# Taking the last row off two weight matrices on GpSimd instead of on TensorE

**Profile.** The page is one execution under the profiler, slowest core; times in us unless marked ns, Lnnn a source line. Parts: engine busy times, 40 slices in busy tenths (PEclk is TensorE's granted clock), DMA queues, the critical chain, the costliest instruction groups (busy, mean ns, idle before and its releaser), DMA issues. The chain is left out here.

```text
span 359.0 us, 7656 instructions
## 1 busy us (share of the span) xinstructions
PE 339.1 (94%) x2271; PEld 243.0 (68%) x2271; DVE 287.4 (80%) x691; ACT 268.8 (75%) x476; POOL 241.8 (67%) x252
## 2 busy tenths in 40 slices
PE   5999999999999999999999999999999989997753
PEld 4776667775888578875788477865788458754533
DVE  5877399769987899869887899779986898579665
ACT  6976786668976898679876898679868897658322
POOL 2481469926976678946976677856975479826833
PEclk9999999999999999999999999999999999999996
DMA  7500190009300580009200670019100750066001
GB/s 259 144 3 1 46 231 22 1 6 222 73 0 3 124 204 0 3 18 229 79 0 0 146 179 0 0 42 238 47 3 4 171 123 4 2 160 136 3 1 58
DMA packets 26752, 26.79 MB, mean 75 GB/s; under 512 B 3553, under 2 KB 18017, under 8 KB 26722
## 3 DMA queue, kind: packets, MB, share of 16 engines
q1 hardware_dynamic: 26048, 26.03, 30.1%
q10 hardware_dynamic: 674, 0.40, 0.4%
HBM read 24.06 MB, written 2.36 MB: 74 GB/s over the span
## 5 line engine op out<-in xcount | busy, mean ns | idle before, releaser
L1632 POOL TENSOR_TENSOR k_lo<-k,k_hi 128x512 fp32r<-128x512 f32 x64 | 88.0, 1399 | 28.1 <-ACT k_hi L801 27.9
L1638 POOL TENSOR_TENSOR o_lo<-gate_out,o_hi 128x512 fp32r<-128x512 f32 x64 | 86.3, 1377 | 13.0 <-ACT o_hi L834 13.0
L809 ACT ACTIVATE e<-bank,minus 128x512 f32<-128x512 f32 x64 | 43.5, 686 | 22.7 <-PE bank L280 21.8
L1253 DVE TENSOR_TENSOR gate_out<-gate_out,z 128x512 f32<-128x512 f32 x64 | 54.5, 888 | 0.5 <-DMA z<-z_all 0.2
L278 PE MATMUL bank<-xt_hi,whi 128*128 128x512 f32 x128 | 53.7, 419 | 0.0
L1215 DVE SCALAR_TENSOR_TENSOR q<-e,bank 128x512 f32<-128x512 f32 x64 | 43.5, 682 | 12.5 <-ACT e L809 11.7
L820 ACT ACTIVATE gate_out<-bank,bias 128x512 f32<-128x512 f32 x64 | 42.1, 689 | 13.9 <-PE bank L280 13.5
L280 PE MATMUL bank<-xt_hi,wlo 128*128 128x512 f32 x128 | 50.7, 396 | 0.0
L279 PE MATMUL bank<-xt_lo,whi 128*128 128x512 f32 x128 | 50.6, 396 | 0.0
L795 ACT ACTIVATE e<-bank,minus 128x512 f32<-128x512 f32 x64 | 42.3, 684 | 8.7 <-PE bank L280 8.5
L1209 DVE SCALAR_TENSOR_TENSOR k<-e,bank 128x512 f32<-128x512 f32 x64 | 42.6, 684 | 3.5 <-ACT e L795 3.0
(11 more groups left out here) (124 smaller groups left out, 688.4 us busy)
## 6 DMA issues: line engine op xcount, KB each, us to landing
z<-z_all SPq DMA_DIRECT2D x64, 256.0 KB, 5.4
x_res<-in_L_attn_x_dram SPq DMA_DIRECT2D x8, 256.0 KB, 7.1
x_in<-in_L_attn_x_dram SPq DMA_DIRECT2D x7, 256.0 KB, 6.9
out_dram<-y_out SPq DMA_DIRECT2D x6, 256.0 KB, 6.9
tail<-in_L_attn_Wk_dram SPq DMA_DIRECT2D x1, 512.0 KB, 4.8
tail<-in_L_attn_Wq_dram SPq DMA_DIRECT2D x1, 512.0 KB, 5.8
tail<-in_L_attn_Wg_dram SPq DMA_DIRECT2D x1, 512.0 KB, 6.6
tail<-in_L_attn_Wv_dram SPq DMA_DIRECT2D x1, 512.0 KB, 7.4
```

The lines of the kernel that those rows point to most:

```text
L809: act.activation(e[:, c % RING, :], ybank[c % 2][:, :], ACT.Exp, bias=minus1[:, 0:1]).then_inc(eq_ready, 1)
L1253: dve.tensor_tensor(o[:, c, :], th[:, c, :], z[:, c, :], ALU.mult).then_inc(o_ready, 1)
L1632: pool.tensor_tensor(k_lo[:, i % RING, :], k[:, i % RING, :], k_hi[:, i % RING, :].bitcast(F32), ALU.subtract).then_inc(klo_ready, 1)
L1638: pool.tensor_tensor(o_lo[:, c % RING, :], o[:, c, :], o_hi[:, c % RING, :].bitcast(F32), ALU.subtract).then_inc(olo_ready, 1)
```

**Timings so far.**

| | before |
|---|---|
| median of 3 runs | 365.99 us |
| lowest, highest | 362.26, 366.86 us |
| profiled execution, its own time | 360.85 us |
| its span in the trace | 359.0 us |
| granted clock, mean | 0.99 |
| TensorE products, busy | 339.1 us (94%) |
| VectorE busy | 287.4 us (80%) |
| ScalarE busy | 268.8 us (75%) |
| GpSimd busy | 241.8 us (67%) |
| TensorE busy, 11 to 23 us | 11.98 of 12.00 us |
| GpSimd busy, 11 to 23 us | 8.68 of 12.00 us |

**Computes.**

```python
x = x + _layernorm(attn(_layernorm(x)))
x = x + _layernorm(ffn(_layernorm(x)))
# attn
q, k = elu(x @ Wq) + 1, elu(x @ Wk) + 1
v, g = x @ Wv, sigmoid(x @ Wg + bg)
kv = einsum('bhnd,bhne->bhde', k, v)
z = 1 / clip(einsum('bhnd,bhd->bhn', q, k.sum(-2)), 1e-6)
out = (einsum('bhnd,bhde->bhne', q * 64 ** -0.5, kv) * z[..., None] * g) @ Wo
# ffn: xr, xk mix x with the row before it
out = sigmoid(xr @ W_r) * (square(relu(xk @ W_k)) @ W_v)
```

**Modification.** The centring of the gate's (g) and v's weights moves from TensorE to GpSimd. The last row of each is set on all 128 partitions by a transfer of its own, into `z`, which is empty then; GpSimd subtracts it from the raw weights in place. ScalarE and VectorE read the centred weights from SBUF instead of PSUM. The order of work is also rearranged on all engines, in the first batch, in the loop and at the end.

```diff
+        row_of = {n: z[:, 2 * i:2 * i + 2, :].rearrange("p s n -> p (s n)") for i, n in enumerate("gv")}
 ...
             for n, w in zip("kqgv", (Wk, Wq, Wg, Wv)):
+                if n in "gv":
+                    sp.dma_start(row_of[n], w[C - 1:C, :].to_broadcast([P, HD])).then_inc(ld_row[n], 16)
                 sp.dma_start(w_f[n], w).then_inc(ld_w[n], 16)
 ...
+            def less_last_row(n, half):
+                pool.wait_ge(ld_w[n], 16)
+                pool.wait_ge(ld_row[n], 16)
+                w = w_f[n][0:C - 1, HALF * half:HALF * half + HALF]
+                pool.tensor_tensor(w, w, row_of[n][0:C - 1, HALF * half:HALF * half + HALF],
+                                   ALU.subtract).then_inc(less_row[n], 1)
 ...
             def round_w(n, half):
-                act.wait_ge(w_cent, 2 * i + half + 1)
-                src = wbank[n][half][0:C - 1, :]
+                if n in "gv":
+                    act.wait_ge(less_row[n], half + 1)
+                    src = w_f[n][0:C - 1, HALF * half:HALF * half + HALF]
+                else:
+                    act.wait_ge(w_cent, 2 * i + half + 1)
+                    src = wbank[n][half][0:C - 1, :]
 ...
@@ GpSimd, first
                 rsqrt_x0(1)
+                less_last_row("g", 0)
+                less_last_row("g", 1)
                 split_x(0)
+                less_last_row("v", 0)
                 rest_k(0, 0)
                 rest_k(0, 1)
                 rest_k(0, 2)
+                coefficients()
                 rest_k(0, 3)
                 rest_k(0, 4)
+                less_last_row("v", 1)
                 rest_k(0, 5)
 ...
@@ TensorE, first
                 project_k(0, 0, 3)
-                centre("g", 0)
                 project_k(0, 0, 4)
-                centre("g", 1)
 ...
-                centre("v", 0)
 ...
-                centre("v", 1)
 ...
                 project_g(0, 0, 0)
                 project_g(0, 0, 1)
-                project_g(0, 0, 2)
-                denominators(0)

             def body(b, par, two):
+                denominators(b - 1)
+                project_g(b - 1, 1 - par, 2)
                 project_g(b - 1, 1 - par, 3)
                 project_g(b - 1, 1 - par, 4)
+                transpose_x(b)
                 project_g(b - 1, 1 - par, 5)
-                transpose_x(b)
 ...
                 project_out(b - 1, 0)
-                project_out(b - 1, 1)
                 project_q(b, par, 4)
                 if two:
                     tail_r(b - 2)
+                project_out(b - 1, 1)
                 ktv(b, 0)
                 ktv(b, 1)
+                project_q(b, par, 5)
                 project_out(b - 1, 2)
                 project_out(b - 1, 3)
+                project_q(b, par, 6)
```

More of the change, by code:

```diff
@@ L152, in sandwich @@
         calm_ready, xn_ones = sem("calm_ready"), sem("xn_ones")
+        ld_row, less_row = {n: sem(f"ld_row{n}") for n in "gv"}, {n: sem(f"less_row{n}") for n in "gv"}
         w_cent, prev_zero = sem("w_cent"), sem("prev_zero")
@@ L243, in spread_z @@
                 need(sp, z_out, b, 16 * NT, 16 * NT)
+                if isinstance(b, int) and b == 0:
+                    for n in "gv":
+                        sp.wait_ge(less_row[n], 2)
                 for i in range(QUADS):
@@ L292, in centre @@
                 pe.wait_ge(ld_w[n], 16)
-                if n in "gv":
-                    pe.wait_ge(w_lo_ready, {"g": 1, "v": 5}[n] + half)
                 if n == "q":
@@ L307, in transpose_wm @@
                 pe.wait_ge(ld_mix, 80)
-                pe.wait_ge(wv_ready, 2)
+                pe.wait_ge(w_lo_ready, 2)
                 for n in range(3):
@@ L542, in first @@
                 centre("q", 1)
+                transpose_x0(1)
                 project_k(0, 0, 0)
@@ L546, in first @@
                 project_k(0, 0, 3)
-                centre("g", 0)
                 project_k(0, 0, 4)
-                centre("g", 1)
                 project_k(0, 0, 5)
                 project_k(0, 0, 6)
+                add_ktx(0, 0)
+                add_ktx(0, 1)
                 project_k(0, 0, 7)
-                add_ktx(0, 0)
-                centre("v", 0)
-                add_ktx(0, 1)
                 add_ktx(0, 2)
-                add_ktx(0, 3)
-                centre("v", 1)
                 project_q(0, 0, 0)
                 project_q(0, 0, 1)
+                add_ktx(0, 3)
                 add_ktx(0, 4)
-                add_ktx(0, 5)
                 project_q(0, 0, 2)
                 project_q(0, 0, 3)
-                add_ktx(0, 6)
+                add_ktx(0, 5)
                 project_q(0, 0, 4)
                 project_q(0, 0, 5)
-                transpose_wm()
+                add_ktx(0, 6)
                 add_ktx(0, 7)
@@ L645, in final @@
                 numerators(B - 2, 0, ybank[2:4])
+                numerators(B - 2, 1, (dbank, sbank), other=True)
                 project_k(B - 1, 1, 0)
                 project_k(B - 1, 1, 1)
-                numerators(B - 2, 1, (dbank, sbank), other=True)
                 project_k(B - 1, 1, 2)
+                numerators(B - 2, 2, ybank[2:4])
+                numerators(B - 2, 3, (dbank, sbank), other=True)
                 project_k(B - 1, 1, 3)
-                numerators(B - 2, 2, ybank[2:4])
                 project_k(B - 1, 1, 4)
-                numerators(B - 2, 3, (dbank, sbank), other=True)
                 project_k(B - 1, 1, 5)
+                tail_x2(B - 3)
                 add_ktx(B - 1, 0)
-                tail_x2(B - 3)
-                add_ktx(B - 1, 1)
                 project_k(B - 1, 1, 6)
                 project_k(B - 1, 1, 7)
+                add_ktx(B - 1, 1)
                 add_ktx(B - 1, 2)
@@ L662, in final @@
                 project_q(B - 1, 1, 0)
-                tail_k(B - 3)
[L664 to L668, removed]
+                project_out(B - 2, 0)
+                project_q(B - 1, 1, 1)
+                add_ktx(B - 1, 4)
+                project_q(B - 1, 1, 2)
+                project_out(B - 2, 1)
+                project_out(B - 2, 2)
+                tail_k(B - 3)
                 add_ktx(B - 1, 5)
@@ L671, in final @@
                 project_q(B - 1, 1, 4)
+                add_ktx(B - 1, 6)
                 tail_r(B - 3)
-                add_ktx(B - 1, 6)
                 add_ktx(B - 1, 7)
+                tail_v(B - 3)
+                project_out(B - 2, 3)
                 project_q(B - 1, 1, 5)
-                tail_v(B - 3)
-                project_out(B - 2, 2)
-                project_out(B - 2, 3)
+                project_q(B - 1, 1, 6)
                 project_out(B - 2, 4)
-                project_q(B - 1, 1, 6)
+                project_out(B - 2, 5)
                 project_q(B - 1, 1, 7)
@@ L683, in final @@
                 ktv(B - 1, 1)
[L684 removed]
+                denominators(B - 1)
                 project_out(B - 2, 6)
[L686 removed]
                 project_out(B - 2, 7)
@@ L689, in final @@
                 project_g(B - 1, 1, 0)
+                numerators(B - 1, 0, ybank[2:4])
                 project_g(B - 1, 1, 1)
@@ L720, in final @@
                 end_r(0)
+                end_r(1)
                 end_v(0)
-                end_r(1)
                 end_v(1)
@@ L926, in first @@
                 round_w("k", 0)
+                split_xt0(0)
                 round_w("k", 1)
-                split_xt0(1)
-                split_xt0(0)
                 round_w("q", 0)
                 round_w("q", 1)
+                split_xt0(1)
                 split_x(0)
@@ L935, in first @@
                 exp_k(0, 2)
+                round_w("g", 0)
                 round_k(0, 0)
-                exp_k(0, 3)
                 round_k(0, 1)
                 round_k(0, 2)
-                round_k(0, 3)
[L941 to L947, removed]
+                round_w("v", 0)
+                exp_k(0, 3)
+                exp_k(0, 4)
+                round_w("g", 1)
+                exp_k(0, 5)
+                exp_k(0, 6)
+                round_k(0, 3)
                 round_k(0, 4)
                 round_k(0, 5)
+                exp_k(0, 7)
+                exp_q(0, 0)
+                round_k(0, 6)
+                exp_q(0, 1)
                 round_w("v", 1)
-                exp_q(0, 0)
-                exp_q(0, 1)
-                round_k(0, 6)
                 round_k(0, 7)
@@ L963, in first @@
                 take_kv(0, 1)
+                round_wo()
                 tanh_g(0, 0)
@@ L971, in body @@
                 tanh_g(b - 1, 4)
+                split_xt(b, par)
                 split_x(b)
-                split_xt(b, par)
                 tanh_g(b - 1, 5)
@@ L984, in body @@
                     norm_x1(b - 2, par)
-                round_o(b - 1, 0)
+                exp_k(b, 4)
                 round_k(b, 2)
-                exp_k(b, 4)
                 exp_k(b, 5)
@@ L996, in body @@
                 exp_q(b, 0)
+                round_o(b - 1, 0)
                 exp_q(b, 1)
```

(133 more changed lines are left out.)

29 lines of the change are left out of this document (11 added, 18 removed).

**Predicted.** The prediction took TensorE to bound the kernel: 3.4 us spared, about 2 lost to GpSimd's chain, a gain of 1.5 us in the first batch and nothing for the later order, so 364.4 us, from 359.5 to 369.

**After the run.** Run time went up by 1.8%.

| | before | after |
|---|---|---|
| median (runs) | 364.91 us (6) | 371.45 us (6) |
| lowest, highest | 362.26, 368.19 us | 367.58, 372.88 us |
| ratio to before, 95% interval | 1 | 1.0182 [1.0137, 1.0228] |
| profiled execution, its span | 360.85, 359.0 us | 368.45, 366.7 us |
| GpSimd busy, 11 to 23 us | 8.68 of 12 us | 11.95 of 12 us |

Both profiled executions are faster than the medians, before by 4.1 us and after by 3.0 us, so the two traces need not differ by what typical runs differ by; from here on the cost is taken from the runs, and the traces show where the time lies.

A forecast was written before the change was run, and what follows sets the result against it.

The forecast's parts named there:

- a gain of 1.5 us in the first batch: First batch: what remains of the 3.4 us spared on TensorE after GpSimd's longer chain takes about 2 us back.
- I count nothing for it, with 2 to 3 us either way: Changed order in all later batches: no net effect, since work per batch is the same and TensorE has few gaps.
- The rival: Seven later batches: output products between q's projections make TensorE wait 1.1 us more in each, 374 us; slower by over 2%: 0.07.
- What TensorE would be spared: First batch: four centring products removed at about 0.86 us each, about 3.4 us, the most their removal gives.
- TensorE bounds this kernel where the change acts: From 11 to 23 us TensorE was busy 11.98 of 12 us, and nearly all of every later 42 us stretch.
- What GpSimd would add: First batch: subtractions of 1.4 to 1.5 us each, k_lo some 1.3 us late, the fourth subtraction adding 1.4 us less gaps.
- about 2 of the 3.4 us: First batch: the part of TensorE's saving lost because the last k-product and ktx wait for GpSimd's longer chain.

**Why the prediction was wrong.**

**The main cause.** The prediction said 364.4 us (359.5 to 369), a gain of 1.5 us in the first batch and nothing counted for the rearranged order elsewhere. The kernel took 371.45 us, 1.8% more than before, because of the rearranged last stage. With the old order of the last stage put back and all else as changed, the kernel took 363.27 us, ratio 0.9947 to before; with the new last stage put into the old kernel, which still centres on TensorE, it took 370.15 us, ratio 1.0177. So the new last stage costs about 2% by itself. The moved centring, together with the new order of the first batch and the loop, is not what made the kernel slower; without that new order it does cost 1.2%, as told below.

**The step that failed** was "I count nothing for it, with 2 to 3 us either way", said of the order in all later batches on the ground that TensorE has few gaps there. For the loop that held: 39.97 us a batch before and 39.98 us after. It does not hold for the last stage, where no next batch fills the waits: after 325 us TensorE was busy 21.4 of 34 us before the change. There the chain runs from the reciprocal of the last denominators through the transfers that spread it, VectorE's gating (the multiplication of eight tiles by it), ScalarE's high parts and GpSimd's low parts `o_lo` to the output products, and what stands ahead of a link on its engine or queue delays the end.

Between two traces that differ in the last stage alone (spans 366.7 and 360.5 us) the 6.1 us up to the last store part as follows: 0.35 us up to the seventh batch's denominators, ahead of the stage; 0.99 us from there to the last reciprocal, where with the new order TensorE waits 0.81 us for VectorE ahead of the last denominators and with the old order does not; 3.94 us from the last reciprocal to the last `o_lo`; 0.85 us behind that. Of the 3.94 us, 1.29 came back when VectorE gated the last tile ahead of the feed-forward product of the batch before, which waits for TensorE; another 1.6 came back when the reciprocals' transfers were queued ahead of a store that waits for an earlier batch's output. At the last store the two were worth 1.5 and 0.9 us. The times agree only roughly: the first move took the kernel to 368.68 us, the second with it to 367.93 us, and those two cannot be told apart.

The 0.85 us behind the last `o_lo` stay open. The granted clock of TensorE there was 0.79 with the new last stage and 0.88 with the old one, but the first move has 0.88 too and still takes 18.73 us for that stretch against 18.11, and the old kernel with the new last stage takes 17.57 us.

**The rival** named in the prediction had the right sign and the wrong place. It had the new order make TensorE wait 1.1 us more in each of the seven later batches, 374 us in all. The loop's batches kept their length; the loss came at the end.

**What TensorE would be spared.** Four centring products at 0.86 us, 3.4 us in all, was a price of TensorE's own time; its busy time between 11 and 23 us did fall by 2.3 us. But "TensorE bounds this kernel where the change acts" did not stay true once they were gone: in that stretch TensorE was busy 9.68 of 12 us after the change, GpSimd 11.95. The Trainium skill, page "Trainium Kernel Development and Optimization", section Performance Expectations, calls matmul busy time a bad metric for how close a kernel is to roofline, since matmuls are pipelined; the trace agrees: in the kernel before products shown as 0.39 us long start 0.23 us apart there, and weight loads were busy 8.30 of the 12 us in which products were busy 11.98.

**What GpSimd would add.** The forecast had the gate's weights land near 10.6 us, the subtractions start there and GpSimd's first low part of k (`k_lo`) start 1.3 us late, at 16.2; measured were 10.70 and 15.77 us. The subtractions took 1.27 us each, not 1.4 to 1.5. The term that was mis-sized is what this chain gives back, "about 2 of the 3.4 us". With the moved centring in the old order of all stages, the first batch's denominators started at 37.90 us instead of 35.83 and the second's at 77.36 instead of 73.56, so all 3.4 us went and more, and the kernel took 369.28 us, ratio 1.0118. Of the 2.1 us in the first batch 0.67 lie ahead of its first projection of k (11.94 against 11.27 us) and need not be the centring's: with the first batch unchanged and only the last stage new it starts at 12.16 us. TensorE's four waits there, 3.4 us in all, were for GpSimd's `k_lo` (1.83), VectorE's `k` (0.81) and ScalarE's `k_hi` (0.75). The new order of the first batch and the loop recovers that (0.9947 / 1.0118 = 0.983). With both and the old last stage, the numerators of the first batch start 0.8 us and those of the second 1.5 us later than in the profile of the kernel before, so the forecast gain of 1.5 us cannot be seen in the first batch. By the runs that kernel did take 1.5 us less than the kernel before it was measured beside (363.27 against 364.77 us); no trace places that gain in the first batch, so nothing shows that its agreement with the forecast gain is more than luck.

**A wait that was not the cause.** The longest wait of TensorE in the changed first batch, 2.3 us for the low part of half of x, looked like the loss, with the clock at 0.86 beside it. Forming that tile earlier removed the wait and brought the clock back to 1.00, and the first denominators came only 0.3 us earlier (the kernel took 370.25 us). Shorter waits for GpSimd's `k_lo`, VectorE's `k` and `q`, 2.6 us in all, stood in its place. GpSimd, busy without a gap from 10.7 to 28.8 us in the changed kernel, is the likely bound; no run took work off it to show that.

**What stays open.** The kernel with the moved centring, the new loop and the old last stage was 0.5% faster than the kernel before by the runs, but its span is 1.5 us longer than the one profiled span of before. The runs of the kernel before scatter more, 361.2 to 367.8 us (23 runs), than those of that kernel, 362.15 to 363.72 us (10 runs). Two other profiled kernels with the old loop order, the one with only the new last stage and the one with only the moved centring, show a batch behind the loop of 41.6 and 41.3 us instead of 39.9; in both VectorE's gating waits there for `z` to land (0.74 and 0.43 us), and in the profile of the kernel before it does not. That fits a loop order that depends on when z lands, but no run isolates it; so 1.4 us of what the moved centring alone seems to cost in its trace may be this and not the centring.

**What to carry to other kernels.**

When a change takes work off one engine, look at which engine the next wait is for: here GpSimd had 3.3 of 12 us idle in the stretch into which three of the four subtractions of 1.27 us fell (the first began just ahead of it, the fourth came behind), and its first `k_lo` came 0.84 us later. When a diff also rearranges the order, read the stage that empties the pipeline by itself and follow its chain, transfers included: after 325 us TensorE was busy 21.4 of 34 us, so a wait there adds to the time, while the loop kept its 40 us a batch though its order was changed too. Put the old order of one stage back before you blame the mechanism.

**What the hardware showed that was not expected.**

VectorE's gating of a tile, both inputs in SBUF, took 0.68 us where GpSimd was idle at its start and 0.79 to 1.75 us where it ran `o_lo` beside it; and three `k_lo` on GpSimd took 5.13 us, 1.71 each, while VectorE worked on Wo (two instructions, 2.8 us, one of them with two inputs in SBUF), against 1.26 each for the last three (3.79 us) of the same batch. The Trainium skill, page "SBUF — State Buffer", section Who interferes with whom, states that a VectorE instruction with two SBUF inputs contends with a GpSimd instruction that reads SBUF, one blocking the other; these durations agree, though no run takes one of the two away.

The granted clock of TensorE was 0.86 in the stretch with a wait of 2.3 us (11 to 23 us in the changed kernel): products from 17.96 us on take 0.63 us instead of 0.40 us, the lower level of 1.2 GHz, for about 3 us. With the old last stage a wait of 2.1 us at the same place left it at 1.00. Two more kernels with the same first batch go the same way: with the two moves in the last stage together the wait was 2.8 us and the clock 0.86, with the first move alone 2.1 us and 1.00.
